# Three of four groups of the shared network moved into the cross-attention loop, one pair of score banks, and 22 written-out groups in the experts' loop

**Profiler page.** The page is one execution under the profiler, slowest core; times in us unless marked ns, Lnnn a source line. Parts: engine busy times, 40 slices in busy tenths (PEclk is TensorE's granted clock), DMA queues, the critical chain, the costliest instruction groups (busy, mean ns, idle before and its releaser), DMA issues.

```text
span 847.6 us, 19554 instructions
## 1 busy us (share of the span) xinstructions
PE 713.8 (84%) x4625; PEld 484.0 (57%) x4626; DVE 521.6 (62%) x1723; ACT 248.3 (29%) x519; POOL 412.8 (49%) x540
## 2 busy tenths in 40 slices
PE   6946868678778778789979999999999999997585
PEld 3524545435565556635446666666666666665374
DVE  5534777668778877564226666666666666665265
ACT  1213444235454444220102222222222222222012
POOL 2300555412776777675305555555555555555200
PEclk9985888579888988699989999999999999999798
DMA  8961111000222223436428989999999999986485
GB/s 278 308 211 26 27 25 24 10 15 15 86 86 80 87 85 110 154 130 220 166 78 187 206 186 205 205 206 204 207 207 204 205 208 206 205 202 119 93 262 167
DMA packets 101813, 125.13 MB, mean 148 GB/s; under 512 B 14865, under 2 KB 80897, under 8 KB 101634
## 3 DMA queue, kind: packets, MB, share of 16 engines
q1 hardware_dynamic: 56162, 68.58, 24.5%
q0 software_dynamic: 25152, 35.14, 23.1%
q10 hardware_dynamic: 20448, 20.77, 9.4%
HBM read 71.60 MB, written 50.74 MB: 144 GB/s over the span
## 4 chain that ended last, share of the span: by engine, by line
PE 45%; POOL 15%; SPq 13%; issue 11%; DVE 9%; DMA 3%; DVEq 2%; ACT 1%; ACTq 0%; POOLq 0%
PE ps L877 16%; PE ps L896 12%; POOL rows_d L467 7%; PE ps L887 5%; POOL ltmp L105 4%; SPq L318 4%; PE ps L867 3%; POOL lrs L106 3%; SPq L364 3%; PE ps L932 3%; SPq L329 2%; SPq L365 2%; DVEq L1217 1%; PE ps L743 1%; PE ps L754 1%
## 5 line engine op out<-in xcount | busy, mean ns | idle before, releaser
L489 POOL DMA_INDIRECT acc_d<-reg_q,toks x132 | 205.1, 1554 | 165.6 <-DVE reg_q L1250 153.4
L877 PE MATMUL ps<-wring,reg_q 128*128 x528 | 181.7, 467 | 1.2 <-DVE reg_q L1220 1.2
L896 PE MATMUL ps<-wring,reg_q 88*128 x528 | 136.6, 380 | 0.6 <-ACT reg_q L607 0.6
L896 PEld LDWEIGHTS ps<-wring,reg_q 88*128 88x128 f32 x528 | 99.4, 191 | 38.0 <-issue 7.8
L467 POOL DMA_INDIRECT rows_d<-x_sb,slot x96 | 93.7, 976 | 38.0 <-issue 25.0
L877 PEld LDWEIGHTS ps<-wring,reg_q 128*128 128x128 f32 x528 | 91.6, 194 | 30.2 <-issue 2.9
L1220 DVE COPY reg_q<-ps 128x256 f32<-128x256 f32 x132 | 56.0, 425 | 62.8 <-PE ps L867 60.1
L607 ACT ACTIVATE reg_q<-ps 88x256 f32<-88x256 f32 x132 | 50.2, 380 | 151.6 <-PE ps L887 103.1
L1250 DVE TENSOR_SCALAR reg_q<-ps,wcol 128x256 f32<-128x256 f32 x132 | 63.8, 483 | 30.9 <-PE ps L896 29.7
L611 ACT ACTIVATE reg_q<-ps 128x176 f32<-128x176 f32 x132 | 41.9, 318 | 123.6 <-PE ps L877 123.6
L1230 DVE TENSOR_TENSOR reg_q<-reg_q,ps 128x176 f32<-128x176 f32 x132 | 44.6, 338 | 41.9 <-ACT reg_q L611 41.5
(11 more groups left out here) (182 smaller groups left out, 1092.6 us busy)
## 6 DMA issues: line engine op xcount, KB each, us to landing
wring<-in_wgu SPq DMA_DIRECT2D x64, 352.0 KB
reg_q<-rows_d ACTq DMA_DIRECT2D x134, 136.0 KB
wring<-in_wdn SPq DMA_DIRECT2D x64, 176.0 KB
acc_d<-pad SPq DMA_DIRECT2D x68, 128.0 KB
wring<-acc_d SPq DMA_DIRECT2D x16, 512.0 KB, 4.6
rows_d<-pad SPq DMA_DIRECT2D x33, 136.0 KB
rows_d<-pad POOLq DMA_DIRECT2D x32, 136.0 KB, 2.1
acc_d<-reg_q,toks POOLq DMA_INDIRECT x132, 4.7
```

The source lines that it names most:

```text
L489: g.indirect_dma_start(out=acc_d[:, :], out_offset=bass.IndirectOffsetOnAxis(ap=toks[:, q:q + 1], axis=0), in_=y_sb[:, q, :], in_offset=No ...
L877: last = mm(ps[:, 2 + r, 0:2 * F], xgT[:, r, c * P:(c + 1) * P], wring[:, bass.ds(w_slot * W_SLOT + c * 2 * F, 2 * F)], start=(c == 0), st ...
L896: last = mm(ps[:, 6 + r, 0:D], actT[0:FH, r, c * P:(c + 1) * P], wring[0:FH, bass.ds(slots[0] * W_SLOT + WGU + c * D, D)], start=(c == 0), ...
```

**Timings so far.**

- time, median of 3 runs: 850.93 us (849.38 to 851.45)
- the profiled execution: 849.2 us, span 847.6 us
- cross attention, 190 to 362 us: PE busy 133.42 of 172 us, granted clock 0.84
- shared network and tables, 362 to 430 us: PE busy 60.04 of 68 us, granted clock 1.00
- start of the experts, 430 to 452 us: PE busy 18.45 of 22 us, granted clock 0.84
- experts' loop, 452 to 760 us: PE busy 305.71 of 308 us, granted clock 1.00
- whole span, busy: PE 84%, DVE 62%, POOL 49%, ACT 29%

**Reference program.**

```python
x = _layernorm(x + attn(x, Wq, bq, Wk, bk, Wv, bv, Wo, bo, alibi_slopes))   # 16 heads, causal, tanh cap
x = _layernorm(x + xattn(x, ctx_512, ctx_512))                              # 32 query heads, 8 key/value heads
# the last part, x as 2048 x 256:
scores = softmax(x @ gate_w.T)                 # 64 experts
topk_w, topk_ids = top_k(scores, 6); topk_w /= sum(topk_w) + EPS
routed = sum over the chosen experts of topk_w * down_e(silu(g_e) * u_e)    # 176 hidden
sgu = x @ ws_gate_up.T                         # 2 x 352
shared = (silu(sgu[:, :352]) * sgu[:, 352:]) @ ws_down.T
x = _layernorm(x + routed + shared)
```

**Change tried.** Three of the four groups of the shared network (n = 0, 1, 2) are computed inside the cross-attention loop: a group's four tiles are done with the second normalization when step 4n+5 begins, and steps 4n+5 to 4n+8 take its three pieces of gate and up and then its down products, half of each in the middle of the step and half near its end. Banks 2 and 3, which were the second pair of score banks, hold these products, so both halves of the heads use banks 0 and 1 for their scores. ScalarE does one Silu per step behind the two Exp of the experts' choice. The fourth group stays behind the loop, with its first gate-and-up piece in step 17 ahead of the last counts. VectorE's steps for ranks and for the choice are no longer interleaved. In the experts' loop the 22 groups that always run are written out in place of the hardware loop.

```diff
+        GM = NT // GROUP - 1
+        at_shared = 3 * TOPK * NE + D + 8 * NE
+        shid_m = reg_q[:, at_shared:at_shared + 3 * N512].rearrange("p (f n) -> p f n", f=3)
+        sgate_m = reg_q[:, at_shared + 3 * N512:at_shared + 4 * N512]
...
             sure = T * TOPK // P // XS - 1
-            assert sure % 2 == 1
-            with eng.Fori(0, sure // 2) as pair:
-                for h in range(2):
-                    step(pair * 2 + (1 + h))
+            for n in range(1, sure):
+                step(n)
...
+            def shared_gate(n, f):
+                m = SFC[f][1]
+                sc.wait_ge(sg_mm, n * 3 + (f + 1))
+                wait(sc, sh_in, n * 3 + f)
+                a.activation(sgate_m[0:m, :], ps[0:m, 2, :], ACT.Silu).then_inc(sg_act, 1)
...
+                n, f = divmod(i - GROUP - 1, GROUP)
+                if 0 <= n < GM and f < 3:
+                    shared_gate(n, f)
...
-                if not (isinstance(i, int) and i == 0):
-                    pe.wait_ge(xs_sub, (i - 1) * KC + c + 1)
+                wait(pe, xs_sub, i * KC + c)
                 for g in range(2):
                     half = slice(g * RT, (g + 1) * RT)
                     for b in range(2):
                         t = slice(b * S, (b + 1) * S)
-                        last = mm(ps[t, 2 * c + g, :], x1T[half, r, c, t], xkeys[r][half, c, :, t],
+                        last = mm(ps[t, g, :], x1T[half, r, c, t], xkeys[r][half, c, :, t],
                                   start=True, stop=True)
...
 
-            def shared_up(n, f):
+            def shared_up(n, f, u, bank):
 
                 f0, m = SFC[f]
-                wait(pe, sh_in, n * 3 + (f - 2))
-                for u in range(2):
-                    for k in range(KC):
-                        last = mm(ps[0:m, SBANK[f] + u, :], wsgu_sb[:, k, u * SF + f0:u * SF + f0 + m],
-                                  x2T[:, k, bass.ds(n * N512, N512)], start=(k == 0), stop=(k == KC - 1))
-                last.then_inc(sg_mm, 1)
+                for k in range(KC):
+                    last = mm(ps[0:m, bank + u, :], wsgu_sb[:, k, u * SF + f0:u * SF + f0 + m],
+                              x2T[:, k, n * N512:(n + 1) * N512], start=(k == 0), stop=(k == KC - 1))
+                if u == 1:
+                    last.then_inc(sg_mm, 1)
+
+            def shared_down(n, j, bank, hidden):
+                for f in range(3):
+                    m = SFC[f][1]
+                    last = mm(ps[:, bank, 0:D], hidden[0:m, f, j * P:(j + 1) * P], wsd_sb[0:m, f, :],
+                              start=(f == 0), stop=(f == 2))
+                last.then_inc(sd_mm, 1)
+
+            def shared_half(i, u):
+                n, f = divmod(i - GROUP - 1, GROUP)
+                if not 0 <= n < GM:
+                    return
+                if f < 3:
+                    if u == 0:
+                        pe.wait_ge(x2T_in, (n + 1) * GROUP)
+                        wait(pe, sh_in, n * 3 + f)
+                    if f == 0:
+                        wait(pe, sd_ev, n * GROUP - 1 + u)
+                    shared_up(n, f, u, 2)
+                else:
+                    for j in range(2 * u, 2 * u + 2):
+                        pe.wait_ge(sh_in, n * 3 + 3)
+                        if u:
+                            pe.wait_ge(sd_ev, n * GROUP + j - 1)
+                        shared_down(n, j, 2 + j % 2, shid_m)
 
             def cross_step(i, r):
...
+                if i == NT + 1:
+                    pe.wait_ge(x2T_in, NT)
+                    pe.wait_ge(xs_sub, KC * NT)
+                    for u in range(2):
+                        shared_up(GM, 0, u, SBANK[0])
                 if there(i, -2):
                     pe.wait_ge(sel_in, i - 1)
...
                         pe.wait_ge(lg_in, i - 1)
                     mm(rk_ps[:, 0:NE], tri[:], sel[:, r, :], start=True, stop=True)
                     mm(rk_ps[:, NE:2 * NE], ones[:], sel[:, r, :], start=True, stop=True).then_inc(rk_mm, 1)
+                shared_half(i, 0)
                 if there(i, 1):
                     scores(i + 1, 1 - r, 1)
-                if isinstance(i, int) and i == NT:
-                    pe.wait_ge(x2T_in, GROUP)
-                    pe.wait_ge(xs_sub, KC * NT)
-                    shared_up(0, 0)
                 if there(i):
                     values(i, r, 0)
...
                         last = mm(lg_ps, x2T[:, c, (i - 1) * P:i * P], gw_sb[:, c, :], start=(c == 0), stop=(c == KC - 1))
                     last.then_inc(lg_mm, 1)
-                if isinstance(i, int) and i == NT:
-                    shared_up(0, 1)
...
-            def shared_down(n, r):
-                pe.wait_ge(sh_in, n * 3 + 3)
-                for j in range(GROUP):
-                    wait(pe, sd_ev, n * GROUP + (j - 1))
-                    for f in range(3):
-                        m = SFC[f][1]
-                        last = mm(ps[:, 4 + j % 2, 0:D], shid[0:m, r, f, j * P:(j + 1) * P], wsd_sb[0:m, f, :],
-                                  start=(f == 0), stop=(f == 2))
-                    last.then_inc(sd_mm, 1)
-
-            def shared_step(n, r, more=True):
-                if more:
-                    shared_up(n + 1, 0)
-                shared_down(n, r)
-                if more:
-                    shared_up(n + 1, 1)
-                    shared_up(n + 1, 2)
-
-            shared_up(0, 2)
-            shared_step(0, 0)
-            shared_step(1, 1)
-            pe.wait_ge(tb_cols, 1)
-            pe.wait_ge(sd_ev, 2 * GROUP)
-            pe.transpose(ps[0:8, 4, 0:P], cols[:, 0:8], ident[:]).then_inc(tb_t, 1)
+            pe.wait_ge(sd_ev, GM * GROUP)
+            for f in range(1, 3):
+                for u in range(2):
+                    shared_up(GM, f, u, SBANK[f])
+            for j in range(GROUP):
+                pe.wait_ge(sh_in, GM * 3 + 3)
+                if j >= 2:
+                    pe.wait_ge(sd_ev, GM * GROUP + j - 1)
+                shared_down(GM, j, 4 + j % 2, shid[:, 1, :, :])
+                if j == 1:
+                    pe.wait_ge(tb_cols, 1)
+                    pe.transpose(ps[0:8, 0, 0:P], cols[:, 0:8], ident[:]).then_inc(tb_t, 1)
             pe.wait_ge(tb_row, 2)
-            shared_step(2, 0)
-            shared_step(3, 1, more=False)
             pe.wait_ge(sd_ev, NT)
 
...
                     ve.wait_ge(xp_t, (i - 2) * KC + c + 1)
                 wait(ve, xs_sub, i * KC + (c - 1))
-                s = ps[:, 2 * c:2 * c + 2, :].rearrange("p a (h t) -> p (a h) t", t=S)
+                s = ps[:, 0:2, :].rearrange("p a (h t) -> p (a h) t", t=S)
                 v.tensor_reduce(xmax[:, c, :], s, AX, ALU.max).then_inc(xs_max, 1)
                 ve.wait_ge(xs_max, i * KC + c + 1)
                 v.tensor_tensor(xprob[:, r, c, :].rearrange("p (h t) -> p h t", t=S), s,
                                 xmax[:, c, :].unsqueeze(2).to_broadcast([P, HC, S]), ALU.subtract).then_inc(xs_sub, 1)
 
+            def shared_product(n, f):
+                m = SFC[f][1]
+                wait(ve, sd_mm, n * GROUP)
+                ve.wait_ge(sg_act, n * 3 + (f + 1))
+                v.tensor_tensor(shid_m[0:m, f, :], sgate_m[0:m, :], ps[0:m, 3, :], ALU.mult).then_inc(sh_in, 1)
+
+            def shared_rows(n, j, bank):
+                ve.wait_ge(sd_mm, n * GROUP + (j + 1))
+                v.tensor_tensor(share[:, n * GROUP + j, :], ps[:, bank, 0:D], x_sb[:, n * GROUP + j, 0:D],
+                                ALU.add).then_inc(sd_ev, 1)
+
+            def shared_products(i):
+                n, f = divmod(i - GROUP - 2, GROUP)
+                if 0 <= n < GM:
+                    if f < 3:
+                        shared_product(n, f)
+                    else:
+                        for j in range(2, GROUP):
+                            shared_rows(n, j, 2 + j % 2)
+
+            def shared_first_rows(i):
+                n, f = divmod(i - GROUP - 1, GROUP)
+                if 0 <= n < GM and f == 3:
+                    for j in range(2):
+                        shared_rows(n, j, 2 + j % 2)
+
             def cross_step(i, r):
                 if there(i, 1):
                     softmax_in(i + 1, 1 - r, 0)
+                shared_products(i)
                 if there(i, -1):
                     j = i - 1
```

More of the change, by code:

```diff
@@ L569, in cross_step @@
                     a.activation(texp[:], top[:, 2:8], ACT.Exp, bias=lnmax[:, 0:1], accum_out=tsum[:]).then_inc(lg_exp, 1)
+                n, f = divmod(i - GROUP - 1, GROUP)
+                if 0 <= n < GM and f < 3:
+                    shared_gate(n, f)
             tiles(sc, cross_step, 2, 2)
-            def shared_silu(n):
-                for f in range(3):
-                    m = SFC[f][1]
[L577 to L583, removed]
+            sc.wait_ge(xv_mm, KC * NT)
+            for f in range(3):
+                m = SFC[f][1]
+                sc.wait_ge(sg_mm, GM * 3 + (f + 1))
```

(31 more changed lines are left out.)

**Forecast.** The prediction took GpSimd's scatter period of 11.29 us a tile to bound cross attention, with TensorE just inside it. It summed 851 + 6 (stalls) + 2 (later pad stores) + 1 (colder start) - 2 (written-out loop) to 858 us, range 846 to 872.

**After the run.** New time over old: 1.0608, so slower.

The changed kernel takes 901.74 us (median of 4 executions, 900.82 to 903.87) against 850.19 us for the kernel before (849.38 to 851.45): a ratio of 1.0608, 95% interval 1.0584 to 1.0633. It is about 6% slower. The profiled execution spans 899.7 us against 847.6 us, so the traces have 52.1 us to explain.

What follows compares the result with a forecast made beforehand.

Steps and rivals of the forecast that it cites:

- The direction: For the whole kernel: slower by over 0.3%, chance 0.65; within 0.3% had 0.15, faster by over 0.3% had 0.2.
- GpSimd's period: In the second half of cross attention: GpSimd's same scatter comes back after 11.29 us, one tile, and sets the pace.
- 7.2 us of old work and 3.9 us of new work a tile: In twelve cross-attention tiles: TensorE at full clock needs 11.1 us a tile, just inside GpSimd's 11.29.
- 0.5 us a tile: In the twelve tiles: stalls for the Exp and Silu switch and the single pair of score banks, 6 us in all.
- the clock would rise most of the way to full: In the twelve tiles: TensorE's granted clock rises from 0.83 most of the way to 1.00.
- taking work out from behind cross attention gives nothing back: Behind cross attention: little comes back, since SyncE's 32 pad stores are the chain from 370.12 to 422.92 us and stay.
- the pad stores start later: At the end of cross attention: the last counts stand behind half a down product and a gate-and-up pair, some 2 us.
- The colder start: Before the experts: TensorE idles and starts them colder, costing 1 us.
- the written-out loop: In the experts' loop: writing out 22 groups saves at most 2 us, since TensorE is busy 99.40 of 100 us.
- The switch between Exp and Silu: On ScalarE in the twelve tiles: causes some stalls, counted within the 0.5 us a tile.

**Why the prediction was wrong.**

The forecast was 858 us, 846 to 872; the kernel took 901.74. The direction was right and the time far outside.

The step that failed: TensorE's work was set against GpSimd's period as a sum. 7.2 us of old work and 3.9 us of new work a tile at full clock make 11.1, just inside 11.29, so only 0.5 us a tile was allowed for stalls, 6 us in all. For these tiles the sum itself was sound: the matmuls alone, put into the loop at the same places but with nobody to read them, beside one pair of score banks, gave 11.50 and 11.68 us a tile in two traces and took 866.77 us, no more than one pair of score banks without them (873.95). What was left out is the order in which the engines hand the PSUM banks to each other. TensorE and VectorE became one serial loop, 13.98 us long in tiles with gate and up, and tiles around the down products took 14.8 to 17.9 us. Twelve tiles lost 36.1 us.

**The main cause** is where the shared product stands on VectorE. It frees banks 2 and 3 for TensorE's next shared work, and it stood behind the first softmax half of the next tile, 2.5 us; the next scores stood behind that shared work on TensorE. With the product moved ahead of the softmax, and no other difference, the kernel took 874.71 us: 27 of the 52 us. TensorE's waits ahead of shared work fell from 17.2 us to 3.3 in 90 us, VectorE's waits for scores from 24.7 to 0.4 us over the twelve tiles, and the round, from one tile's softmax to the next, from 13.98 to 11.97 us. Part of this probably came by way of the clock: over those tiles the granted clock rose from 0.90 to 0.96, and TensorE's busy time fell from 142.9 to 135.5 us.

**The second cause** is the single pair of score banks, which the forecast had lumped into the 0.5 us. By itself it made the kernel before 24 us slower (873.95 us), because the second half's scores wait for the first half's subtraction: a round of 10.43 us at a granted clock of 0.96, but 13.03 at 0.64. The changed kernel lost 9.1 us before any shared work ran, where the forecast, which counted stalls only in the twelve tiles, had nothing, and two pairs for the first five tiles brought 7 us back (894.93 us). The costs can't simply be added: unread matmuls in those twelve tiles lifted TensorE's granted clock from 0.72 to 0.97, and this probably takes away part of the pair's price. With the product first, 25.6 us of span remain (873.2 against 847.6): 9.1 before the shared work, 10.5 in the twelve tiles, 5.8 from there to the first pad store and 0.2 behind it. One pair with the unread matmuls made the twelve tiles only 0.5 and 2.7 us longer than before in two traces, so most of the 10.5 comes with what the real products need beside TensorE's work: their hand-offs, the work of VectorE and ScalarE for them, and VectorE's new order of the experts' steps, which no run took apart. In the stretch from there to the first pad store the same unread matmuls cost 5.0 and 3.5 us, so most of the 5.8 is TensorE's added work itself.

The Trainium skill's page Perfetto Trace Analysis says, under Matmuls, that independent matmul groups should rotate through different PSUM banks, so that the evacuation of one overlaps the matmuls of the next. This case's trace agrees: with one pair for each use, 14.4 us of TensorE's waits in 90 us are for a bank to be read.

Point by point, the rest:

- That the clock would rise most of the way to full was right in direction; in the changed kernel it rose less than half of the way, from 0.83 to 0.90 over the twelve tiles. With the product first it came to 0.96.
- That taking work out from behind cross attention gives nothing back was right. SyncE's pad stores fill the stretch with or without it: from their first to the end 477.5 us before and 478.2 after.
- That the pad stores start later because half a group's down products now stand ahead of the last counts, beside a gate-and-up pair that stood there before too, was right in kind and near in size: from the last logits to the first store 6.1 us before (363.98 to 370.12) and 8.7 after (412.75 to 421.49), 2.6 for a forecast of 2; those down products took 2.65.
- The colder start and the written-out loop were set at +1 and -2. From the experts' first transposes to the end the kernel went from 413.45 to 415.30 us, +1.85. In the 25 us from the first of those transposes (432.91 and 483.31 us) the granted clock was 0.76 in place of 0.86, and TensorE did 80 matmuls in place of 86; in the 305 us behind that it did 1394 in place of 1392. So the colder start is seen, and a gain of the size forecast from the written-out loop is not.
- The switch between Exp and Silu was named as a stall. With Exp in both places the one execution measured took 901.74 us, as long as the changed kernel. It costs nothing here.

**What to carry to other kernels.**

Before filling an engine's idle time with other work, don't only add up busy times: follow each buffer that the filler needs to the instruction that frees it, and see what stands ahead of that instruction on its engine. An engine that hands a buffer back should do so before it takes up long work of its own. And see whether what is taken away elsewhere was on the path at all: here a loop of stores ran beside it, so the filler had nothing to win.

**What the runs showed of the hardware.**

More matmuls can cost no time where the granted clock rises with them. With one pair of score banks, twelve tiles took 148.1 us at a granted clock of 0.72; with unread matmuls added, 138.0 and 140.2 us at 0.97 and 0.96 in two traces. In the chain of the kernel with the pair alone eight transposes take 0.89 us at a granted clock of 1.00 (2.4 GHz) and 1.72 at 0.50 (1.2 GHz). Over the timed executions the two kernels overlap (865.74 to 874.53 and 862.05 to 870.04): that the added work costs no time here is shown, that it saves time is not.
The Trainium skill says on its page TensorE: Matmul & The Clock Gate, in What's actually happening, that "the default state is throttled, and activity releases the throttle"; the trace agrees, with 0.72 and 0.97.

A table load of ScalarE takes 1.28 us. Without the 18 of them in the changed kernel (two in each of nine tiles) ScalarE's busy time fell from 270.6 to 246.6 us, and the time stayed at 901.74 us.
The Trainium skill's page ScalarE: Activation LUTs, in What ACT_TABLE_LOAD costs, states about 1283 ns for the load and, with a drain, about 2.66 us for a switch. The trace agrees on the load, not on the whole: the Silu starts 1.30 us after its load starts, with no drain to be seen, and the measurement decides.
